# A counted table of maxima per half slot in place of one level, in a gated cross- and self-attention kernel with a mixture of experts

## The diff under test

For the loop batches, `fill` no longer computes a level; it reads the number of maxima of each half slot from a table, one row per group, keyed by the first half slot of the row. The order of the maxima, their sum (68 in each row), all other items and the other kinds of batch stay as they are. The ring bank of an item follows from its place in the list.

```diff
+MAXIMA = {
+    0: (5, 4, 1, 1, 4, 0, 1, 3, 2, 1, 3, 2, 4, 2, 2, 3, 2, 3, 2, 3, 2, 3, 3, 3, 3, 2, 2, 2),
+    28: (3, 2, 2, 1, 5, 5, 2, 3, 2, 1, 2, 1, 3, 2, 2, 2, 3, 2, 0, 2, 1, 0, 1, 3, 1, 4, 2, 1, 2, 1, 4, 0, 2, 1),
+    62: (3, 1, 2, 3, 3, 3, 3, 2, 2, 2, 3, 1, 3, 1, 4, 2, 1, 2, 1, 3, 1, 1, 1, 1, 1, 0, 3, 3, 2, 4, 0, 1, 3, 2),
+    96: (1, 3, 4, 1, 2, 3, 2, 3, 1, 4, 2, 3, 0, 3, 2, 3, 2, 3, 2, 1, 2, 2, 0, 1, 2, 2, 2, 4, 0, 1, 2, 1, 2, 2),
+}
...
     def fill(lo, hi, items, costs):
+        if kind == "M":
+            for n, k in zip(range(lo, hi), MAXIMA[lo]):
+                out[n] += items[:k]
+                items = items[k:]
+            assert not items
+            return
         level = (sum(costs) + sum(load[lo:hi])) / (hi - lo)
         i, due = 0, 0.0
         for n in range(lo, hi):
             due += level - load[n]
             while i < len(items) and (due >= costs[i] / 2 or n == hi - 1):
```

## What the kernel has to compute

```python
q = heads(x @ Wq + bq); k = heads(x @ Wk + bk); v = heads(x @ Wv + bv)
att = where(causal, einsum('bhqd,bhkd->bhqk', q, k) * scale, -inf)
y = einsum('bhqk,bhkd->bhqd', softmax(att), v)
qc = heads(x @ Wcq + bcq); kc = heads(ctx @ Wck + bck); vc = heads(ctx @ Wcv + bcv)
y = y + einsum('bhqk,bhkd->bhqd', softmax(einsum('bhqd,bhkd->bhqk', qc, kc) * scale), vc)
x = x + tanh(g_xattn) * (y @ Wp + bp)
x = x + tanh(g_ffn) * moe(layernorm(x))        # router, top 4 of 32 experts, shared expert
```

## Where the time went without the edit

| | before |
|---|---|
| median of 3 runs | 4887.42 us (4887.12 to 4890.01) |
| profiled execution | 4881.34 us, span 4879.6 us |
| TensorE busy | 4356.3 us, 89% of the span |
| VectorE busy | 3535.7 us, 72% |
| ScalarE busy | 2695.0 us, 55% |
| GpSimd busy | 1646.9 us, 34% |

### Its profile

The page is one execution under the profiler, slowest core; times in us unless marked ns, Lnnn a source line. Parts: engine busy times, 40 slices in busy tenths (PEclk is TensorE's granted clock), DMA queues, the critical chain, the costliest instruction groups (busy, mean ns, idle before and its releaser), DMA issues. The chain is left out here.

```text
span 4879.6 us, 75161 instructions
## 1 busy us (share of the span) xinstructions
PE 4356.3 (89%) x25317; PEld 1906.5 (39%) x25317; DVE 3535.7 (72%) x7733; ACT 2695.0 (55%) x5523; POOL 1646.9 (34%) x2163
## 2 busy tenths in 40 slices
PE   5999999999999999999999999999999996688882
PEld 2333333334343433333333333333333332477771
DVE  5787788787878787878787887787777783244443
ACT  1665656565655556565656565656565653344441
POOL 1122323232323232323232232323232313488883
PEclk7999999999999999999999999999999997899996
DMA  5453435454444344445444544454444443888888
GB/s 113 74 93 71 110 81 105 78 110 80 103 80 100 79 99 83 109 83 107 84 102 83 99 82 98 91 98 94 98 94 93 97 98 110 190 151 148 150 150 243
DMA packets 363502, 513.25 MB, mean 105 GB/s; under 512 B 64124, under 2 KB 227820, under 8 KB 363176
## 3 DMA queue, kind: packets, MB, share of 16 engines
q1 hardware_dynamic: 268240, 380.43, 37.5%
q0 software_dynamic: 87728, 115.39, 13.4%
q10 hardware_dynamic: 7208, 13.26, 0.8%
HBM read 288.49 MB, written 201.27 MB: 100 GB/s over the span
## 5 line engine op out<-in xcount | busy, mean ns | idle before, releaser
L673 ACT ACTIVATE prob<-scores 128x512 f32<-128x512 f32 (+3 forms) x4352 | 2150.4, 561 | 1331.0 <-PE scores L477 1301.0
L867 DVE TENSOR_REDUCE pmx<-ring 128x1 f32<-128x512 f32 (+1 forms) x3328 | 1999.7, 662 | 185.7 <-PE ring L555 174.0
L477 PE MATMUL scores<-stacks 98*128 98x512 bf16 (+3 forms) x4352 | 1274.2, 370 | 71.2 <-ACT prob L673 39.8
L499 PE MATMUL outs<-prob,vt 128*32 128x512 f32 x8704 | 1096.1, 576 | 11.6 <-POOL prob L1069 10.6
L555 PE MATMUL ring<-stacks 96*128 96x512 bf16 x3072 | 985.7, 390 | 87.0 <-DVE pmx L867 77.9
L477 PEld LDWEIGHTS scores<-stacks 98*128 98x128 bf16 (+1 forms) x4352 | 338.0, 99 | 1245.9 <-ACT prob L673 715.9
L867 DVE TENSOR_REDUCE mc<-ring 128x1 f32<-128x128 f32 (+3 forms) x1024 | 438.9, 482 | 153.5 <-PE ring L572 118.0
L1583 POOL DMA_INDIRECT scratch_sums<-e_yo,e_tok x320 | 496.0, 1550 | 118.9 <-issue 89.6
L1069 POOL TENSOR_SCALAR_AFFINE_SELECT prob<-prob 128x512 f32<-128x512 f32 x256 | 167.9, 656 | 1073.4 <-ACT prob L673 1071.5
L555 PEld LDWEIGHTS ring<-stacks 96*128 96x128 bf16 x3072 | 303.4, 99 | 510.7 <-DVE pmx L867 243.6
L1139 POOL TENSOR_TENSOR split<-rest,split 128x512 bf16<-128x512 f32 (+1 forms) x224 | 218.5, 975 | 823.6 <-DVE split L961 823.2
(11 more groups left out here) (165 smaller groups left out, 3758.0 us busy)
## 6 DMA issues: line engine op xcount, KB each, us to landing
stacks<-scratch_parts SPq DMA_DIRECT2D x768, 128.0 KB, 7.0
stacks<-scratch_parts SPq DMA_DIRECT2D x384, 136.1 KB, 10.3
scratch_parts<-split SPq DMA_DIRECT2D x64, 768.0 KB, 4.4
e_xin<-scratch_slots SPq DMA_DIRECT2D x160, 289.0 KB
scratch_parts<-split SPq DMA_DIRECT2D x32, 816.8 KB, 4.5
num<-oc POOLq DMA_DIRECT2D x256, 64.0 KB
den<-scratch_inverses POOLq DMA_DIRECT2D x63, 256.0 KB, 8.8
ct<-in_ctx_t_dram SPq DMA_DIRECT2D x16, 800.5 KB, 8.2
```

The lines of the kernel that those rows point to most:

```text
L477: eng.matmul(ps[0:m, k, q0:T], kst[g][0:KR + 2, j, k0:k0 + m], qst[g][0:KR + 2, j, qc + q0:qc + T], start=True, stop=True).then_inc(scored ...
L499: mm = eng.matmul(po[32 * j:32 * j + 32, q0:T], vt[ch][0:m, VW * vi + VE * hl:VW * vi + VE * hl + 32], prob[0:m, n % 2, j, q0:T], start=kt ...
L673: eng.activation(prob[0:m, n % 2, j, q0:T], ps[0:m, i % SB, q0:T], ACT.Exp, scale=SCALE).then_inc(exped.sem, 1)
L867: eng.tensor_reduce(dst, src, AX.X, ALU.max).then_inc(free_of(part, it), 1)
```

## Timing with the edit

The edit saved 1.6% of the run time.

The kernel with the table took 4810.31 us (median of 4 runs, 4805.95 to 4812.31) where the kernel before took 4887.27 us beside it: 77 us less. The ratio is 0.9841, with an interval of 0.9826 to 0.9855. The forecast was 4850 us: the direction came true, the size was more than twice the 37 us forecast.

The account below looks back on a forecast made before the run. TensorE, executing in order, was taken to bound the loop. A third of the 102 us of ring waits, about 34 us, came off 4887 us, giving 4853, rounded to 4850 us; range 4800 to 4905 us.

Parts of the forecast that it names:

- TensorE sets the pace, and the ring is where it loses: In the loop TensorE is busy 470 of 500 us; moved maxima should let VectorE empty ring banks during projections.
- a third of the ring waits go: In the loop batches, a third of TensorE's waits for ring banks was taken as gone, about 34 us.
- the ring waits are worth 102 us: Loop matmuls' listed waits for VectorE to empty ring banks, 98 us in 3,260, scaled to about 3,400 us of loop.
- 30 us lost in 500: In the loop, TensorE's loss while a matmul stands at the head and cannot go: 30 us in 500.
- score waits of 33 us: In the loop batches, TensorE's waits for an exponential to empty a score bank, worth about 33 us.
- the old level charges nothing for TensorE's other work: The old deal charges 0.82 us per full-width maximum, nothing for TensorE's other work in a half slot, so is crude.
- The way to the other side: Thirteen half slots with four or five maxima over four ring banks delay scores, adding 53 us: 4940 us; chance of slower 0.23.

Follow-up runs that it names:

- run 25: Not a follow-up run: the words come from "both kernels run 25,317 matmuls", the matmul count of the kernels before and after the change.

## Afterwards

### Why the direction was right and the size too small

**Main cause.** TensorE runs its matmuls in order, and in the loop it stood 19.85 us per batch in front of matmuls into ring banks, the four banks that take recomputed scores and projections, which VectorE had not yet emptied or for which data was not ready (counted from matmul start to matmul start, less the quick step). The table cut that to 13.70 us: 14 x 6.15 = 86 us. It gave back 14 x 1.66 = 23 us in front of scores, and 8 us came off at the weighted values: together 71 us, next to the 71.6 us between the spans of the two traced executions. That VectorE's pace is behind it was shown by cutting VectorE's cross maxima to 128 of 512 columns in both kernels, with TensorE's work unchanged: the table's gain fell from 77 to 30 us (4689.83 to 4659.79 us). What the 30 us rest on was not taken apart; the maxima of own keys kept their length. TensorE's clock is a small part of the gain: 8.8 us of a batch ran at the lower of its two levels before and 7.8 with the table, which at half the speed is worth at most 14 x 0.5 = 7 us. That is an estimate from the clock records of the two traces.

**Right: TensorE sets the pace, and the ring is where it loses.** The forecast was that maxima moved between half slots let VectorE empty banks while TensorE does other work, with no instruction added. That is what the trace shows: both kernels run 25,317 matmuls, and the ring stall falls by more than any other.

**Right, by a guess: a third of the ring waits go.** 6.15 of 19.85 us is 31%. No row supported the third, so that is luck in part. If it was meant net of what returns elsewhere, the 23 us that came back in front of scores come off, and 63 of 278 us are left, 23%.

**Wrong: the ring waits are worth 102 us.** This is the step that failed. They are worth 14 x 19.85 = 278 us. The forecast added up the waits listed for matmuls (98 us in 3,260 us), took a third, and so had 34 us where the ring gave 86. A ring matmul's weights are loaded ahead of it, and most of the wait for VectorE stands with that load: 317 us (254.5 + 62.5) in 3,200 us of loop, beside 103 us (82.1 + 20.9) with the matmuls; some of it lies under a matmul that still runs, which the count from start to start leaves out. The listed waits are short in themselves, too: a ring matmul is recorded as 0.38 us long, but the next one starts 0.22 us after it, so a stall of up to 0.16 us shows no idle time and a longer one shows 0.16 us less. For that reason the forecast's "30 us lost in 500", read from TensorE's busy time, was too low as well: the counted stall is 29.6 us in a batch of 252, 59 us in 500. A small part is the length of the loop, 14 x 252 = 3,528 us and not 3,400. The Trainium skill, Perfetto Trace Analysis, section "Tensor Engine Instruction (MATMUL, LD_WEIGHTS)", says that a matmul's end is computed and not observed, and that weight loads can be pulled ahead of matmuls in flight. The trace agrees: 0.38 us are recorded for a step of 0.22 us, and the loads carry three times the wait that the matmuls do.

**Too small as well: score waits of 33 us.** By the same count they are 14 x 8.81 = 123 us, and they rose to 147 us.

**Wrong: that the old level charges nothing for TensorE's other work.** In the kernel's `deal` every split is charged 1.8, values 1.35, the hidden layer 2.9 and most other items 0.3 to 1.0; only the moves of stacks, the scatter, and the scores, exponentials and weighted values that every slot has are free. What is shown is that costs of VectorE alone are worse. When the one level was kept and its costs were replaced by VectorE's durations alone, the ring stall fell to 16.40 us per batch but the stall before scores rose from 8.81 to 13.38 us, and the kernel took 4905.53 us, 25 us more than before. With such a level pacing for VectorE alone is not enough; the table loses only 1.66 us there.

**The way to the other side, 53 us of loss in half slots with four or five maxima over four ring banks, is partly real.** Slots 0, 16, 38 and 45, which got such half slots, stall 0.26, 0.72, 0.26 and 0.65 us longer: 1.9 us per batch, about 26 us in all. Six other slots that got one changed by -0.19 to +0.09 us. The loss is paid inside the net gain.

**A reason formed after the result fell.** The largest fall of one stretch in the traces was under the router's choices, three slots in which VectorE has long work of its own. Taking five maxima out of that stretch alone made the kernel slower (4891.23 us against 4880.44): the three slots lost 5.2 us, and the next two grew by 4.1. Nine other moves on top of these five, under two layer normalisations and behind changes of group, brought 33 us. With the table's row for the group of the choices put back to the old counts, 55 of the 77 us stayed. What part of the other 34 moves matters was not taken apart, and why the five moves pay only together with others stays open; three slots of the first group that had six maxima before and have four or five with the table are 0.25 us less stalled each, 14 x 0.75 = 10 us.

### What to carry to other kernels

Measure an in-order engine's stall by the steps from start to start, not by its idle time: here the listed matmul waits held about a third of the ring stall. Leave out instructions that start together, as their quick step is not their pace. A local fall in a trace is no gain until the next slots are added: an item taken out of a stretch that another engine bounds only moves the wait. When filler work is dealt over time, charge it against every engine that it feeds or covers for: pacing it for VectorE alone cost 25 us here.

### What the runs showed of the hardware that was not expected

A long ring wait can cost twice. In one batch before the change TensorE waited 3.54 us for a maximum in slot 41, and behind it eight weighted matmuls took 1.94 us where the next eight took 1.07. The granted clock of the stretches behind that wait and somewhat later, in the kernel before:

```profile
1508.00:1512.00 4.00, 4.00 (x14) 0.82 (x14) 3.83 (x12) 1.07 (x2) 0.00 (x0) 0.50 1.08 157
1513.00:1517.00 4.00, 4.00 (x26) 0.97 (x26) 3.86 (x11) 2.79 (x6) 0.00 (x0) 1.00 1.07 155
```

The first is at the lower level of 1.2 GHz, the second at 2.4. By the clock records of the traces the clock fell in slot 41 in 12 of the 14 batches before, in 7 with the table, and in 1 with VectorE's maxima cut and the old counts. The clock is a small part of the result: over the whole span the mean granted clock is 0.960 before and 0.962 after. With VectorE's maxima cut and the old counts it is 0.974, and 1.7 us of a batch are at the lower level instead of 8.8. Estimated at half the speed, at most 14 x 3.6 = 50 us of the 180 us that this cut brings are clock and not fewer waits.
